# The sixteen states of a scan summed on VectorE instead of TensorE, and sixteen more key tiles projected beside it

**Profile.** The page is one execution under the profiler, slowest core; times in us unless marked ns, Lnnn a source line. Parts: engine busy times, 40 slices in busy tenths (PEclk is TensorE's granted clock), DMA queues, the critical chain, the costliest instruction groups (busy, mean ns, idle before and its releaser), DMA issues.

```text
span 1358.7 us, 28116 instructions
## 1 busy us (share of the span) xinstructions
PE 1240.2 (91%) x12607; PEld 942.9 (69%) x12607; DVE 759.4 (56%) x581; ACT 572.3 (42%) x808; POOL 363.6 (27%) x215
## 2 busy tenths in 40 slices
PE   4999899999979999999999999897999999697875
PEld 4786698787756666767777777675877878484411
DVE  1632779897425776663333333545998989543311
ACT  0220555874314444444333433255777778102100
POOL 5320215542415556663432433300000000000000
PEclk9999999999989999999999999998999999798999
DMA  9677644444323333343224223177767565275897
GB/s 268 242 279 309 230 132 140 134 137 147 114 104 110 138 125 124 125 147 132 94 110 161 102 94 134 53 302 277 267 241 260 204 218 190 76 297 186 317 409 305
DMA packets 56406, 252.54 MB, mean 186 GB/s; under 512 B 6736, under 2 KB 8400, under 8 KB 37920
## 3 DMA queue, kind: packets, MB, share of 16 engines
q1 hardware_dynamic: 49232, 236.80, 47.6%
q10 hardware_dynamic: 6048, 11.01, 2.4%
q0 software_dynamic: 1008, 2.95, 0.6%
HBM read 199.10 MB, written 51.64 MB: 185 GB/s over the span
## 4 chain that ended last, share of the span: by engine, by line
PE 71%; DVE 11%; issue 6%; DMA 6%; SPq 4%; ACT 1%; POOL 0%; DVEq 0%; POOLq 0%
PE pk L876 18%; PE pk L623 9%; PE pk L886 9%; PE pk L900 6%; PE pk L929 6%; PE pk L917 5%; DVE big L1736 4%; PE pk L600 3%; PE pk L592 3%; PE pk L912 2%; DMA big<-in_wv 2%; DVE big L1713 2%; SPq L449 2%; PE pk L833 2%; PE pk L579 1%
## 5 line engine op out<-in xcount | busy, mean ns | idle before, releaser
L1713 DVE TENSOR_REDUCE big<-pk 128x4 f32<-128x2048 f32 (+1 forms) x100 | 224.9, 2249 | 247.4 <-PE pk L900 247.2
L1736 DVE TENSOR_TENSOR big<-big 128x2048 f32<-128x2048 f32 x97 | 222.4, 2292 | 35.3 <-ACT big L1342 17.0
L1160 ACT ACTIVATE big<-pk 128x512 f32<-128x512 f32 (+4 forms) x137 | 81.7, 610 | 360.0 <-PE pk L623 125.2
L1323 ACT ACTIVATE big<-pk,cols 128x512 f32<-128x512 f32 (+1 forms) x100 | 68.1, 681 | 209.6 <-PE pk L876 209.6
L553 POOL TENSOR_TENSOR key_l<-big,key_h 128x512 fp32r<-128x512 f32 (+1 forms) x100 | 125.1, 1274 | 85.2 <-ACT key_h L1160 85.2
L523 POOL TENSOR_TENSOR fill_l<-big,fill_h 128x512 fp32r<-128x512 f32 x56 | 95.4, 1707 | 157.3 <-ACT fill_h L1160 157.3
L1342 ACT ACTIVATE big<-pk 128x1536 f32<-128x1536 f32 (+2 forms) x98 | 123.8, 1263 | 0.0
L929 PE MATMUL pk<-big 128*32 128x128 f32 x3136 | 110.5, 278 | 12.4 <-issue 11.1
L506 POOL TENSOR_TENSOR rstd<-var,mhalf 128x1 f32<-128x1 f32 x9 | 5.0, 551 | 421.9 <-DVE var L1754 307.5
L917 PEld LDWEIGHTS pk<-big 32*128 32x128 f32 x3136 | 107.9, 188 | 12.4 <-issue 8.6
L917 PE MATMUL pk<-big 32*128 32x128 f32 x3136 | 109.5, 272 | 6.8 <-issue 6.8
(11 more groups left out here) (321 smaller groups left out, 2286.6 us busy)
## 6 DMA issues: line engine op xcount, KB each, us to landing
big<-in_moe SPq DMA_DIRECT2D x96, 512.0 KB, 14.4
big<-in_ctxT SPq DMA_DIRECT2D x24, 1024.0 KB, 6.9
k_spill<-big SPq DMA_DIRECT2D x24, 1024.0 KB, 4.8
big<-k_spill SPq DMA_DIRECT2D x24, 1024.0 KB, 5.0
big<-v_spill SPq DMA_DIRECT2D x24, 1024.0 KB, 5.4
v_spill<-big SPq DMA_DIRECT2D x10, 1024.0 KB, 4.8
v_spill<-big SPq DMA_DIRECT2D x36, 256.0 KB, 3.3
big<-in_ctxT SPq DMA_DIRECT2D x34, 256.0 KB, 3.0
```

The lines of the kernel that those rows point to most:

```text
L1160: return nc.scalar.activation(dst, src, ACT.Copy)
L1713: V.tensor_reduce(peak[:, b, 4 * g:4 * g + 4], pk[:, 0:4, 0:KEYS[b]], AX, ALU.max).then_inc(max_done, 1)
L1736: V.tensor_tensor(p_sum, p_sum, p_T[T % 2], ALU.add).then_inc(added, 1)
```

**Old kernel.**

- time, median of 3 runs: 1364.69 us (1362.29 to 1368.45)
- the profiled execution, its own time: 1360.49 us
- its span in the profile: 1358.7 us
- mean granted TensorE clock, share of full speed: 0.979
- TensorE (matmul) busy: 1240.2 us, 91%
- VectorE busy: 759.4 us, 56%
- ScalarE busy: 572.3 us, 42%
- GpSimd busy: 363.6 us, 27%
- scan, first to last VectorE scan (start to start): 244.33 to 315.88 us

**Computes.**

```python
# layer 0, selective scan: 1024 channels, 16 states, 128 steps
def step(hst, inp):
    u_tk, d_tk, B_tk, C_tk = inp
    dA = jnp.exp(d_tk[:, :, None] * A)
    dBu = (d_tk * u_tk)[:, :, None] * B_tk[:, None, :]
    hst = hst * dA + dBu
    y = jnp.einsum('bds,bs->bd', hst, C_tk)      # the sum over 16 states
    return (hst, y)
_, ys = jax.lax.scan(step, h0, xs)
y = ys.transpose(1, 0, 2) + uc * D
y = y * jax.nn.silu(z)
mamba_out = y @ out_proj_w.T
...
# layer 1, cross attention: cond is the context, 12,544 rows of 512
kv = cond @ wkv.T + bkv
k, v = jnp.split(kv, 2, axis=-1)
attn = jax.nn.softmax(jnp.einsum('bnhd,bmhd->bhnm', q, k) * scale, axis=-1)
o = jnp.einsum('bhnm,bmhd->bnhd', attn, v).reshape(B, N, C)
```

**Patch.** The sum over the sixteen states moves from TensorE (sixteen products with the identity into PSUM) to VectorE (one reduction per chunk over a view whose innermost axis is the state, 128 elements of 4 bytes apart). The three scan buffers become one. TensorE makes 420 filling passes in one go where it made 8 groups of identity products and 228 passes between and behind them. The values of 72 key tiles are projected in layer 0 instead of 56, and ScalarE's order of decays and copies is spread to match.

```diff
-FILLED = 56
+FILLED = 72
-             ... dB=(28288, 8192, 5632))
+             ... dB=28288)
@@ fill_bank
-            return (2, 3, 1)[(i - FILL_ON_SP) % 3] if i < 41 else 2 + i % 2
+            return (2, 3, 1)[(i - FILL_ON_SP) % 3]
@@ SyncE
                 if i == FILLED - 5:
-                    sp.wait_ge(*dve_s["hc7"])
-                    sp.wait_ge(*pe_s["ys7"])
+                    sp.wait_ge(*dve_s["ys7"])
                     load(R(w["raw_k"], 2048), "wk", "l1x_k")
@@ TensorE
             fill(180)
-            for c in range(DC):
-                pe.wait_ge(*dve_s[f"hc{c}"])
-                if c == 4:
-                    pe.wait_ge(fill_copied, 41)
-                hc = R(t["dB"][c % 3], NS, P)
-                for s in range(NS):
-                    m = mm(pk[:, c // 4, (c % 4) * P:(c % 4 + 1) * P], ident, hc[:, s, :],
-                           start=(s == 0), stop=(s == NS - 1))
-                m.then_inc(*pe_s.done(f"ys{c}"))
-                fill(30 if c < DC - 1 else 18)
+            fill(420)
             pe.wait_ge(*dve_s["y2"])
@@ ScalarE
                 decay(c, 1).then_inc(*act_s.done(f"dA{c}"))
-                fill_takes((32, 34, 36, 39, 41, 44, 46, 49)[c])
+                fill_takes((32, 36, 41, 45, 50, 54, 59, 63)[c])
@@ VectorE
             for c in range(DC):
...
-                if c >= 3:
-                    dve.wait_ge(*pe_s[f"ys{c - 3}"])
                 link(V.tensor_tensor(hs, bc(ud[:, c, :].unsqueeze(1), P, NS, P), Bb, ALU.mult))
                 dve.wait_ge(*act_s[f"dA{c}"])
                 link(V.memset(dA[:, :, 0:1], 0.0))
                 step(V.tensor_tensor_scan(hsf, dAf, hsf, 0.0, ALU.mult, ALU.add), f"sc{c}")
-                step(V.tensor_tensor(hs, banks(4, 16), hs, ALU.mult), f"hc{c}")
-            dve.wait_ge(*pe_s["ys7"])
+                link(V.tensor_tensor(hs, banks(4, 16), hs, ALU.mult))
+                step(V.tensor_reduce(dl[:, c, :], hs.rearrange("p s t -> p t s"), AX, ALU.add), f"ys{c}")
             for c in range(DC):
                 m = V.scalar_tensor_tensor(out=ud[:, c, :], in0=uc[:, c, :], scalar=cols[:, 60 + c:61 + c],
-                                           in1=pk[:, c // 4, (c % 4) * P:(c % 4 + 1) * P], op0=ALU.mult, op1=ALU.add)
+                                           in1=dl[:, c, :], op0=ALU.mult, op1=ALU.add)
             step(m, "y2s")
```

More of the change, by code:

```diff
@@ L65 @@
 L0A_T = dict(hT=21504, qkT=22016, v=23040, p=23552, pT=24576, cT=25600, ao=21504,
-             u=26112, sz=22016, uc=23040, dl=24064, ud=25088, Bb=26112, dA=34432, dB=(28288, 8192, 5632))
+             u=26112, sz=22016, uc=23040, dl=24064, ud=25088, Bb=26112, dA=34432, dB=28288)
 FFN_W = dict(w1=10240, w2=15872, w3=0)
@@ L1635, in _ @@
             for c in range(DC):
-                dA, hs = R(t["dA"] + (c % 2) * 2048, NS, P), R(t["dB"][c % 3], NS, P)
-                dAf, hsf = R(t["dA"] + (c % 2) * 2048, NS * P), R(t["dB"][c % 3], NS * P)
-                if c >= 3:
-                    dve.wait_ge(*pe_s[f"ys{c - 3}"])
+                dA, hs = R(t["dA"] + (c % 2) * 2048, NS, P), R(t["dB"], NS, P)
+                dAf, hsf = R(t["dA"] + (c % 2) * 2048, NS * P), R(t["dB"], NS * P)
                 link(V.tensor_tensor(hs, bc(ud[:, c, :].unsqueeze(1), P, NS, P), Bb, ALU.mult))
```

**Predicted.** The prediction took VectorE to pace layer 0's scan stage and TensorE to pace layer 1's stage. Its terms, 26 us for the scan plus 2 for GpSimd minus 47 in layer 1, gave -19 us: 1345 us, range 1328 to 1357.

**Effect.** New time over old: 0.9894, so faster.

| | before | after |
|---|---|---|
| median time, four runs each | 1364.15 us | 1350.01 us (1344.48 to 1352.78) |
| ratio to before, 95% interval | 1 | 0.9894 (0.9863 to 0.9926) |
| span of the profiled execution | 1358.7 us | 1345.7 us |
| mean granted TensorE clock | 0.979 | 0.968 |
| TensorE, VectorE busy | 1240.2, 759.4 us | 1225.2, 786.3 us |

What follows compares the result with a forecast made beforehand.

Steps and rivals of the forecast that it cites:

- The reduction with its stride: Scan stage, layer 0: each reduction of 2048 elements, 512 bytes apart, takes VectorE 3.75 us, with 0.04 us for the dependence.
- The scan stage 26 us longer: Layer 0: eight reductions add 30.3 us on VectorE, its 4.4 us wait goes, so the stage ends some 26 us later.
- VectorE as the pacemaker of the scan before: Scan stage before: VectorE sets the pace at about 10.4 us a channel; TensorE takes the same, so neither waits long.
- Layer 1's saving of 47.2 us: Layer 1, paced by TensorE: sixteen key tiles' values are no longer projected, 2.95 us each, so 47.2 us come off.
- TensorE's side would not set the end and wait some 11 us: Scan stage: 420 passes take TensorE 95.5 us against 80.4 us before, +15 us; it would then wait some 11 us.
- If the stride costs nothing, 1333 us: Scan stage, alternative case: with a free stride, TensorE's +15 us and VectorE's +14 us give 1333 us in all.
- An allowance of 2 us for GpSimd beside VectorE: Scan stage: more of GpSimd's subtractions run beside VectorE, for which 2 us were added.
- The rival that 512 bytes read far slower than 64: Scan stage: 4 ns an element, 8.3 us a reduction, scan 62 us longer, about 1380 us; chance of slower 0.07.

**Why the prediction was right in direction and range, with one term too large and some steps misread.**

The forecast was 1345 us (1328 to 1357); 1350 us was measured, a gain of 14 us where 19 were forecast. The main cause of the outcome is an exchange: sixteen tiles' values leave layer 1, where TensorE sets the pace, and are worth 43.5 us there (16 x 2.72); the scan of layer 0 pays 26.3 us for it, because eight strided reductions of 3.88 us lie on VectorE's chain, which has no gap. The runs that took the change apart bear that out. With the sum on VectorE alone, the kernel took 1389.6 us against 1363.4 (ratio 1.0206); with the extra tiles alone, sums still on TensorE, 1368.2 us (1.0026). Neither half gains. Together they do: the scan stage gets 26.3 us longer and TensorE is rid of eight groups of identity products (8 x 3.57 = 28.6 us), and that is room for the 192 extra passes, which take 43.6 us at 0.227 us each.

- **The reduction with its stride: right.** The forecast priced it at 3.75 us, from a reduction of 400 elements 64 bytes apart (0.85 us) that cost about 1.75 ns an element, against 1.05 contiguous. It took 3.88 us. With the same number of sums over neighbouring elements it took 2.29 us, so the stride is the cost and not the 128 short sums. The Trainium skill says of this, in "Advanced Engine Details and Errata", section "SBUF Cachelines", that accesses which each fall into another 16-byte line pay a penalty; the trace agrees, and the penalty was about the same per element at 64 and at 512 bytes.
- **The scan stage 26 us longer: right.** First scan to gated result went from 86.9 to 113.2 us, +26.3. VectorE was busy 111.4 us of it.
- **VectorE as the pacemaker of the scan before: misread.** The forecast started from VectorE taking about 10.4 us a channel. Its scans start 10.2 us apart; it is TensorE whose groups come every 10.39 us (3.57 + 6.82), without a gap on the chain of waits, and for which VectorE waits 4.39 us at the end. With 24 more passes behind each group and the sums left on TensorE, the stage grew by 42.8 us. The sum came out all the same, because it took that wait of 4.4 us off.
- **Layer 1's saving of 47.2 us: the term that was mis-sized.** The forecast took 2.95 us a tile from a piece of the chain of waits that spans a tile's twelve passes from the first start to the last modelled end. The passes start 0.227 us apart, so that twelve cost 2.72 us, and the spacing of the maxima fell by just that, from 6.57 to 3.85 us. The chain before shows it too: twelve passes of a key projection make a piece of 2.95 us where no values precede them, and of 2.72 us right behind a tile's values (start us, us):

```profile
605.09 2.95 PE pk L876 x12
612.79 2.95 PE pk L886 x12
615.74 2.72 PE pk L876 x12
```

Sixteen tiles are 43.5 us, 3.7 us less than forecast. The two profiles show 42.3 us between first and last maximum.
- **TensorE's side would not set the end and wait some 11 us: right that it didn't, wrong in the margin.** The 420 passes were put at 95.5 us. They took 104.6 us (252.7 to 357.3), as their operands came late from ScalarE and GpSimd (7.1 us of waits) and the clock fell once behind the longest wait, to six passes 0.43 us apart, and ended only 3.1 us before VectorE. With ScalarE's sixteen decays of a chunk split into two halves, and copies of key tiles between them, TensorE waited 8.8 us and the time stayed at 1349.5 us: the margin costs little as long as VectorE is last.
- **"If the stride costs nothing, 1333 us": wrong.** Without the stride the kernel took 1355.3 us. VectorE was done 9.4 us earlier, but the passes were held up 13.5 us, took 112.1 us instead of the 95.5 us that the forecast gave them, and ended at 366 us. With ScalarE's decays split as well it took 1344.0 us. With 56 tiles, where the passes have room, the same edit saved 15 us (1389.6 to 1374.5). Two limits lay within 3 us of each other, and the forecast saw one.
- **An allowance of 2 us for GpSimd beside VectorE: not needed.** VectorE's scans and multiplications by the input together took 0.9 us less than before, although 37 subtractions ran in the stage instead of 21. What came on top was an output projection of 10.03 us instead of 6.88 at a granted clock of 0.72, behind a wait of TensorE, which made its step 2.6 us longer, and a first scan 2.8 us later. That the 2 us stood in for some of it is luck. The later first scan comes from ScalarE, which starts on the first decays at 241.13 instead of 238.28 us, behind key tiles whose passes began later; in the eight profiles of this study the first scan starts at 244.3 to 248.4 us, so whether the change makes it later isn't shown.

The rival that 512 bytes read far slower than 64 (8.3 us a reduction) fell with the 3.88 us measured.

**What to carry to other kernels.**

Work taken off an engine is worth something only if other work is ready to fill the gap: here the extra tiles by themselves gained nothing, the sum on VectorE by itself lost 26 us, and both together gained 14. Price a group of pipelined matmuls that is to go by the spacing of their starts, or by the spacing of what waits for them, not by the length of its piece on the chain. Before shortening the engine that ends last, look how close the next one ends, and what feeds it.

**What the runs showed of the hardware that was not expected.**

A reduction over sixteen float32 elements 512 bytes apart took 3.88 us for 2048 elements a partition, 2.29 us over neighbouring ones: 1.7 times.

GpSimd's subtraction of 512 elements, which reads two operands from SBUF, took 1.26 to 1.31 us wherever VectorE ran only a reduction or the multiplication that reads PSUM, instructions with one SBUF operand. Where it began inside a scan, which reads two, it did not end before the scan: in all eight profiles such a subtraction ended 1.06 to 1.17 us behind the scan's end, and the longest took 5.5 us. In the changed kernel, beside a reduction (timeline; start us, us):

```profile
253.96 3.90 DVE L1633 TENSOR_REDUCE big<-big 128x128 f32<-128x2048 f32 x1
254.68 1.29 POOL L522 TENSOR_TENSOR fill_l<-big,fill_h 128x512 fp32r<-128x512 f32 x1 [0.77 <-ACT fill_h L1150]
```

In the kernel without the stride, beside a scan that ends at 265.21 us. The second of the two subtractions began at 260.99 us, and TensorE waits for its end at 266.29 us:

```profile
258.16 8.12 POOL L522 TENSOR_TENSOR fill_l<-big,fill_h 128x512 fp32r<-128x512 f32 x2 [0.99 <-ACT fill_h L1150]
259.97 5.24 DVE L1631 TENSOR_TENSOR_SCAN big<-big 128x2048 f32<-128x2048 f32 x1
266.33 0.50 PE L622 MATMUL pk<-wv_h,fill_h 128*128 128x512 f32 x1 [1.24 <-POOL fill_l L522]
```

It goes the other way too: a scan that started with no subtraction under way took 4.42 us, most others 5.2 us. The Trainium skill says in "SBUF — State Buffer", section "Who interferes with whom", that a VectorE instruction with two SBUF inputs contends with a GpSimd instruction that reads SBUF, and one with at most one SBUF input, outside VectorE's two-port modes, does not; the trace agrees.

The mean subtraction took 1.75 us in the changed kernel and 2.34 us in the one without the stride. The length of the reduction is not shown to be the reason: with the strided reductions and 56 tiles the mean was 2.7 us. What differs is when the subtractions come: in the kernel without the stride seven of eight that began inside a scan did so in its first 1.1 us and waited it out nearly whole, in the changed kernel two of eight.
